# Values made tile by tile inside the last Sinkhorn iteration, with smaller changes in passes A and B, the projections and the scan

### Which function is being tuned?

```python
logits = jnp.einsum('bhqd,bhkd->bhqk', q, k) / jnp.sqrt(jnp.float32(D))   # q, k, v: x @ W + bias, 8 heads of 64
def body(_, la):
    la = la - logsumexp(la, axis=-1, keepdims=True)
    la = la - logsumexp(la, axis=-2, keepdims=True)
    return la
log_alpha = jax.lax.fori_loop(0, 20, body, logits)
out = jnp.einsum('bhqk,bhkd->bhqd', jnp.exp(log_alpha), v)
...
def step(h, inp):                       # the scan, 256 channels, 16 states
    dt_t, B_t, C_t, u_t = inp
    dA = jnp.exp(dt_t[:, :, None] * A)
    h = h * dA + (dt_t * u_t)[:, :, None] * B_t[:, None, :]
    y_t = jnp.einsum('bdn,bn->bd', h, C_t)
    return (h, y_t)
```

### What does the change do?

- The last iteration of a head makes one fresh tile (tile 0) instead of three, in an order of its own, with two logit buffers. VectorE scales each tile's values as soon as its factor is known, and TensorE adds the tile's values at once, in banks 6 and 7.
- In pass A ScalarE stores the projections of `qq` and `kk` two steps sooner, after steps 4, 8, 12 and 16.
- In pass B the row sums of two tiles are made together.
- The queries are evacuated in two halves, and only the key projection still waits for the output copy.
- In the scan one product covers both channel halves, the next state's input product stands ahead of this state's output product, and a scan's product waits on a semaphore for the pair of scans.

```diff
 FAST_FLOOR = 2.0 ** -110
-REFRESHED = [range(0, 3), range(3, 6), range(6, 9), range(9, 12), range(12, 15), range(13, 16)]
+REFRESHED = [range(0, 3), range(3, 6), range(6, 9), range(9, 12), range(12, 15), range(13, 16), range(0, 1)]
 LEAD = (0, 9, 10, 11) + 13 * (12,)
-PERIOD = len(REFRESHED)
+PERIOD = len(REFRESHED) - 1
+LAST = PERIOD
 SHARE = 4
-ORDERS = {3: "hhhfhfhhpphpfhph"}
-SUM_AFTER = {3: (8, 10, 10, 11)}
+ORDERS = {3: "hhhfhfhhpphpfhph", 1: "hhhfhhphhphphhhp"}
+SUM_AFTER = {3: (8, 10, 10, 11), 1: (3, 3, 3, 3)}
 SAFE_ROWSUM = 2.0 ** -9.5
...
         JOB_AFTER = (4, 8, 12, 16)
-        JOB_STORED_AFTER = (6, 10, 14, 18)
+        JOB_STORED_AFTER = (4, 8, 12, 16)
         V_AFTER = (20, 22, 24, 26)
...
         UNITS = [sum(len(units(v)) for v in range(u)) for u in range(PERIOD + 1)]
-        UNITS_PER_HEAD = FAST // PERIOD * UNITS[PERIOD] + UNITS[FAST % PERIOD]
+        UNITS_PER_HEAD = FAST // PERIOD * UNITS[PERIOD] + len(units(LAST))
         VECTOR_SUMS = NT - SHARE
...
                 pe.wait_ge(dup_ready, 6 * (n + 1))
-                pe.wait_ge(out_stored, n + 1)
                 for c in range(NC):
                     last = pe.matmul(banks[:, c, :], wqd[:, :, :].rearrange("p a d -> p (a d)"),
                                      xT[:, c * CH:(c + 1) * CH], start=True, stop=True)
-                last.then_inc(qd_made, 1)
+                    if c % 2:
+                        last.then_inc(qd_made, 1)
+                pe.wait_ge(out_stored, n + 1)
                 for c in range(NC):
...
             def pass_a(n):
-                pe.wait_ge(qd_stored, n + 1)
                 for m in range(2 * NT):
                     t, half = m // 2, m % 2
+                    if m < 2:
+                        pe.wait_ge(qd_stored, 2 * n + m + 1)
                     if m < 2:
...
                     last.then_inc(b_ready, 1)
-                    if half and t >= 2:
-                        pe.wait_ge(w_ready, wdone + t - 1)
-                        rowsum(t - 2, t == 2, False)
+                    if half and t >= 3 and t % 2:
+                        for j in (t - 3, t - 2):
+                            pe.wait_ge(w_ready, wdone + j + 1)
+                            rowsum(j, j == 0, False)
                 for j in (NT - 2, NT - 1):
...
-            def fresh_logits(i, done, lu, j, c):
+            def fresh_logits(i, done, lu, j, c, buffers):
                 if lu < NC:
                     pe.wait_ge(row_ready, NC * i + c + 1)
-                if lu >= 3:
-                    pe.wait_ge(unit_done, done + lu - 2)
-                pe.matmul(banks[:, 4 + lu % 3, :], kk[:, j * P:(j + 1) * P], qq[:, c * CH:(c + 1) * CH],
+                if lu >= buffers:
+                    pe.wait_ge(unit_done, done + lu - buffers + 1)
+                pe.matmul(banks[:, 4 + lu % buffers, :], kk[:, j * P:(j + 1) * P], qq[:, c * CH:(c + 1) * CH],
                           start=True, stop=True).then_inc(unit_ready, 1)
-            def iteration(i, done, wdone, u, last_iteration):
+            def values(j, first, last_one):
+                for c in range(NC):
+                    last = pe.matmul(banks[HD * (c % 2):HD * (c % 2) + HD, 6 + c // 2, :], vals[:, j, :],
+                                     expo[:, j, c * CH:(c + 1) * CH], start=first, stop=last_one)
+                return last
+
+            def iteration(i, done, wdone, u, n, last_iteration):
                 pe.wait_ge(urow_ready, i + 1)
...
                     for lu, (r, jj, c) in todo[LEAD[k]:LEAD[k + 1]]:
-                        fresh_logits(i, done, lu, jj, c)
-                    pe.wait_ge(w_ready, wdone + k + 1)
-                    if not last_iteration:
+                        fresh_logits(i, done, lu, jj, c, 2 if last_iteration else 3)
+                    if last_iteration:
+                        pe.wait_ge(v_scaled, NT * n + k + 1)
+                        last = values(j, k == 0, k == NT - 1)
+                    else:
+                        pe.wait_ge(w_ready, wdone + k + 1)
                         last = rowsum(j, k == 0, k == NT - 1)
-                if not last_iteration:
-                    last.then_inc(rowsum_ready, 1)
-
-            def values(n):
-                pe.wait_ge(v_scaled, n + 1)
-                for t in range(NT):
-                    for c in range(NC):
-                        last = pe.matmul(banks[HD * (c % 2):HD * (c % 2) + HD, c // 2, :], vals[:, t, :],
-                                         expo[:, t, c * CH:(c + 1) * CH], start=(t == 0), stop=(t == NT - 1))
-                last.then_inc(out_made, 1)
+                last.then_inc(out_made if last_iteration else rowsum_ready, 1)
...
                             i = n * FAST + q * PERIOD + u
-                            iteration(i, n * UNITS_PER_HEAD + q * UNITS[PERIOD] + UNITS[u], NT * (i + n + 1), u, False)
+                            iteration(i, n * UNITS_PER_HEAD + q * UNITS[PERIOD] + UNITS[u], NT * (i + n + 1), u, n, False)
                     i = n * FAST + FAST - 1
-                    iteration(i, n * UNITS_PER_HEAD + FAST // PERIOD * UNITS[PERIOD], NT * (i + n + 1), 0, True)
-                    values(n)
+                    iteration(i, n * UNITS_PER_HEAD + FAST // PERIOD * UNITS[PERIOD], NT * (i + n + 1), LAST, n, True)
         @block.scalar
         def _(act):
             def project(n):
                 act.wait_ge(bias_scaled, 3 * (n + 1))
-                act.wait_ge(qd_made, n + 1)
-                act.activation(qd[:, :], flat(banks, 0, NC), ACT.Identity, bias=bqd_scaled[:, :],
-                               scale=HD ** -0.5).then_inc(qd_stored, 1)
+                for half in range(2):
+                    columns = slice(2 * CH * half, 2 * CH * (half + 1))
+                    act.wait_ge(qd_made, 2 * n + half + 1)
+                    act.activation(qd[:, columns], flat(banks, 2 * half, 2), ACT.Identity, bias=bqd_scaled[:, :],
+                                   scale=HD ** -0.5).then_inc(qd_stored, 1)
...
-            def iteration(i, done, wdone, u):
+            def iteration(i, done, wdone, u, buffers):
                 group = slice(fresh_tiles(u)[0], fresh_tiles(u)[-1] + 1)
...
                     act.wait_ge(unit_ready, done + lu + 1)
-                    act.activation(expo[:, j, c * CH:(c + 1) * CH], banks[:, 4 + lu % 3, :], ACT.Exp,
+                    act.activation(expo[:, j, c * CH:(c + 1) * CH], banks[:, 4 + lu % buffers, :], ACT.Exp,
                                    bias=expbias[:, j:j + 1], accum_out=parts[:, r, c:c + 1]).then_inc(unit_done, 1)
...
                             i = n * FAST + q * PERIOD + u
-                            iteration(i, n * UNITS_PER_HEAD + q * UNITS[PERIOD] + UNITS[u], NT * (i + n + 1), u)
+                            iteration(i, n * UNITS_PER_HEAD + q * UNITS[PERIOD] + UNITS[u], NT * (i + n + 1), u, 3)
                     i = n * FAST + FAST - 1
-                    iteration(i, n * UNITS_PER_HEAD + FAST // PERIOD * UNITS[PERIOD], NT * (i + n + 1), 0)
+                    iteration(i, n * UNITS_PER_HEAD + FAST // PERIOD * UNITS[PERIOD], NT * (i + n + 1), LAST, 2)
                     act.wait_ge(out_made, n + 1)
                     act.wait_ge(out_free, n + 1)
-                    act.activation(outT[:, :, :].rearrange("p c n -> p (c n)"), flat(banks, 0, 2),
+                    act.activation(outT[:, :, :].rearrange("p c n -> p (c n)"), flat(banks, 6, 2),
                                    ACT.Copy, scale=1.0 / FAST_LIFT).then_inc(out_stored, 1)
...
-            def iteration(i, done, u):
+            def iteration(i, done, u, n, last_iteration):
                 dve.wait_ge(lnrow_ready, i + 1)
...
                     dve.reciprocal(w[:, j:j + 1], total[:, u % 2, j:j + 1]).then_inc(w_ready, 1)
+
+                def scale_values(k):
+                    how, j = tiles[k]
+                    dve.wait_ge(w_ready, NT * (i + n + 1) + k + 1)
+                    dve.tensor_scalar(vals[:, j, :], vals[:, j, :], FAST_LIFT, w[:, j:j + 1], ALU.mult,
+                                      ALU.mult).then_inc(v_scaled, 1)
...
                         inverse(k - 1)
+                    if last_iteration and k >= 2:
+                        scale_values(k - 2)
                 inverse(NT - 1)
+                if last_iteration:
+                    scale_values(NT - 2)
+                    scale_values(NT - 1)
...
                             iteration(n * FAST + q * PERIOD + u,
-                                      n * UNITS_PER_HEAD + q * UNITS[PERIOD] + UNITS[u], u)
-                    iteration(n * FAST + FAST - 1, n * UNITS_PER_HEAD + FAST // PERIOD * UNITS[PERIOD], 0)
-                    dve.wait_ge(w_ready, NT * ITERS * (n + 1))
-                    dve.tensor_scalar(wlift[:, :], w[:, :], FAST_LIFT, None, ALU.mult).then_inc(wlast_ready, 1)
-                    dve.wait_ge(wlast_ready, n + 1)
-                    dve.tensor_tensor(vals[:, :, :], vals[:, :, :],
```

(45 more changed lines are left out.)

### Where does the old version spend its time?

How to read it: one execution, slowest core, us unless ns; L and a number is a source line. 1 busy time by engine, 2 the same in 40 slices (tenths; PEclk the granted TensorE clock), 3 DMA queues, 4 the chain that set the end, 5 groups by cost and what they waited for, 6 DMA issues and landing times. The chain is left out here.

```text
span 13310.6 us, 179850 instructions
## 1 busy us (share of the span) xinstructions
PE 11782.1 (89%) x58882; PEld 3696.6 (28%) x58882; DVE 9960.1 (75%) x16538; ACT 7944.9 (60%) x14595; POOL 6065.8 (46%) x1899
## 2 busy tenths in 40 slices
PE   6666898989999898989899998989898999989897
PEld 2222322222222222222222222222222222222223
DVE  7777686877778686868777786868687777868684
ACT  2223475666667575756666675757566666757573
POOL 3322263644536262636445362626364453626262
PEclk6666899999999999999999999999999999999997
DMA  0000000000000000000000000000000000000001
GB/s 13 5 5 5 6 1 3 1 3 1 3 1 1 3 1 3 1 3 1 5 2 3 1 1 3 1 3 1 3 1 3 1 3 2 1 3 1 3 1 41
DMA packets 44101, 48.39 MB, mean 4 GB/s; under 512 B 14884, under 2 KB 35886, under 8 KB 41774
## 3 DMA queue, kind: packets, MB, share of 16 engines
q1 hardware_dynamic: 43094, 35.39, 0.9%
HBM read 20.70 MB, written 14.68 MB: 3 GB/s over the span
## 5 line engine op out<-in xcount | busy, mean ns | idle before, releaser
L540 DVE SCALAR_TENSOR_TENSOR f_expo<-f_expo,f_banks 128x2048 f32<-128x2048 f32 x2736 | 6193.6, 2272 | 325.1 <-ACT f_ub L408 324.6
L591 POOL TENSOR_TENSOR f_expo<-f_expo,f_ub 128x2048 f32<-128x2048 f32 x1216 | 5530.0, 4588 | 1966.4 <-ACT f_ub L408 1966.4
L299 PE MATMUL f_banks<-f_expo,f_w 128*1 128x512 f32 x38912 | 4430.8, 592 | 36.5 <-DVE f_w L494 36.5
L308 PE MATMUL f_banks<-f_qq,f_kk 128*128 128x512 f32 x7296 | 3729.5, 647 | 16.8 <-DVE f_qq L526 11.8
L413 ACT ACTIVATE f_expo<-f_expo,f_floor 128x2048 f32<-128x2048 f32 x1216 | 2428.1, 1998 | 605.0 <-POOL f_expo L591 604.8
L419 ACT ACTIVATE f_expo<-f_banks,f_expbias 128x512 f32<-128x512 f32 x3648 | 2494.7, 691 | 466.7 <-PE f_banks L308 340.3
L308 PEld LDWEIGHTS f_banks<-f_qq,f_kk 128*128 128x128 f32 x7296 | 1355.6, 200 | 2410.7 <-issue 1225.7
L587 POOL TENSOR_TENSOR f_expbias<-f_expbias,f_lntotal 128x3 f32<-128x3 f32 x304 | 59.7, 196 | 4092.4 <-ACT f_lntotal L400 4092.4
L299 PEld LDWEIGHTS f_banks<-f_expo,f_w 128*1 128x1 f32 x38912 | 859.2, 83 | 3365.6 <-issue 2429.4
L526 DVE TENSOR_TENSOR f_qq<-f_qq,f_lnrow 1x512 f32<-1x512 f32 x1216 | 847.0, 697 | 896.7 <-ACT f_lnrow L403 866.4
L286 PE MATMUL f_banks<-f_qq,f_kk 128*128 128x512 f32 x2048 | 1016.5, 632 | 61.6 <-ACT f_expo L393 34.8
(11 more groups left out here) (207 smaller groups left out, 6202.6 us busy)
## 6 DMA issues: line engine op xcount, KB each, us to landing
head_out<-f_outT SPq DMA_DIRECT2D x32, 256.0 KB, 3.2
o_heads_T<-head_out SPq DMA_DIRECT2D x8, 1024.0 KB, 10.5
m_x_tok<-in_x SPq DMA_DIRECT2D x8, 256.0 KB, 2.6
xn_T<-m_xnT SPq DMA_DIRECT2D x8, 256.0 KB, 2.0
partial<-m_fin SPq DMA_DIRECT2D x8, 256.0 KB, 2.2
f_xT<-xn_T SPq DMA_DIRECT2D x2, 1024.0 KB, 5.1
o_base<-partial SPq DMA_DIRECT2D x8, 256.0 KB, 3.4
out<-o_done SPq DMA_DIRECT2D x8, 256.0 KB, 2.3
```

The costliest lines, as they stand in the source:

```text
L299: last = pe.matmul(banks[32 * c:32 * c + 1, 7, :], w[:, j:j + 1], expo[:, j, c * CH:(c + 1) * CH], start=first, stop=last_one)
L308: pe.matmul(banks[:, 4 + lu % 3, :], kk[:, j * P:(j + 1) * P], qq[:, c * CH:(c + 1) * CH], start=True, stop=True).then_inc(unit_ready, 1)
L540: dve.scalar_tensor_tensor(out=expo[:, j, :], in0=expo[:, j, :], scalar=FAST_FLOOR, in1=flat(banks, 0, NC), op0=ALU.max, op1=ALU.mult, acc ...
L591: pool.tensor_tensor(expo[:, j, :], expo[:, j, :], ub[:, :], ALU.mult).then_inc(product_ready, 1)
```

### How long did it take before?

| what | value |
|---|---|
| time, median of 2 runs | 13303.16 us (13298.45 to 13307.87) |
| the profiled execution's own time | 13312.41 us |
| its span | 13310.6 us |
| busy: TensorE / VectorE / ScalarE / GpSimd | 11782.1 / 9960.1 / 7944.9 / 6065.8 us |
| mean granted TensorE clock | 0.919 of full |
| L540, a tile's product and sum on VectorE | x2736, 2272 ns each |
| L331, values on TensorE | x2048 records, 473.2 us busy, 224.5 us idle before it |
| L464 and L374, maximum and exponential of pass A | 299.8 and 312.0 us idle before them |
| L1316, the scan on VectorE | x256, 1304 ns each |
| output copies of the last heads (L443) | the first of three at 11697.5 us, the last at 13158.6 us |

### What was expected?

Limits assumed: serial VectorE then TensorE at a head's end, TensorE in pass B, VectorE in the scan. Savings of 260 + 130 + 16 + 32 + 58 = 496 us gave 12807 us; predicted 12810 us, range 12710 to 12920.

### Faster or slower?

Change in run time: -1.2%.

The changed kernel takes 13161.02 us (13159.13 to 13162.91), the kernel before 13303.16 us: a ratio of 0.9884 with a 95% interval of 0.9868 to 0.9900. By this ratio it is 1.2% faster, less than the 2% to which the forecast had given a chance of 0.95. The two medians lie 142 us (1.1%) apart, where 496 us were forecast.

A forecast was written before the change was run, and what follows sets the result against it.

The forecast's parts named there:

- values inside the last iteration: Head's end: VectorE's last iteration and TensorE's values overlap instead of running serially; 16 us saved per head, 260 us in sixteen.
- scan products for both halves, in the states: Scan: two products of 0.687 us become one of 1.22; 0.45 us per state, 128 states, 58 us saved.
- paired row sums in pass B: Pass B: seven visits fewer to row sums on TensorE save 2 us per head, 32 us.
- pass A's stores two steps sooner: Pass A: earlier stores open ScalarE's 2.24 us wait for four intervals and the first values; about 8 us per head, 130 us.
- earlier query projection: Query projection starts before the output copy ends; 1 us per head, 16 us saved.
- Scans stop waiting on each other's products: 0.45 us per state.: Scan, VectorE taken as the limit: one wide product and no scan waits on products; 128 states, 58 us.
- plus sixteen small scalings, about 29 us in all: Last iteration: VectorE has eleven full products instead of nine, 2.29 us each, and the scalings; about 29 us.
- 36 us after the first update: Last iteration: TensorE starts after about 7 us, has some 29 us of work, ends about 36 us after the first update.
- TensorE being the limit there: Pass B: TensorE sets the pace, so seven visits fewer, some 0.3 us each, save 2 us per head.
- The rival named with 13400 us: Small matmul bursts keep TensorE at 1.2 GHz, values take twice 29.41 us, pass A's gaps unchanged; chance of slower 0.01.

### Why was the prediction wrong?

The main cause: VectorE and GpSimd kept each other waiting in two of the parts that were to bring time, and in a third that the change left alone. With the scalings of the values moved from VectorE to ScalarE the kernel took 12961.3 us, and with GpSimd's additions held back until the next scans were done, and nothing else altered, 13070.08 us, against 13161.02 us. The forecast priced VectorE's instructions by their durations alone, as if nothing on GpSimd could touch them. Of 348 us missed, about 234 us are this (109 in the values, 87 in the states of the scan, 38 in the subtractions), 77 us are pass B with its paired row sums, 20 us lie between the groups of the scan, of which 6 us were traced to a wait, and 17 us are smaller sizes.

| part of the forecast | forecast, us | measured, us |
|---|---|---|
| values inside the last iteration | -260 | -151 (55.84 to 46.43 us, 16 heads) |
| scan products for both halves, in the states | -58 | +29 (82.5 to 86.1 us, 8 groups) |
| between the groups of states | 0 | +20 |
| row subtractions ahead of iteration 1 | 0 | +38 (13 instead of 4 heads at 4.2 us) |
| paired row sums in pass B | -32 | +45 (85.25 to 88.09 us, 16 heads) |
| pass A's stores two steps sooner | -130 | -109 (62.39 to 55.58 us, 16 heads) |
| earlier query projection | -16 | -20 |
| sum | -496 | -148 (spans 153 us apart) |

The head terms take the last head for all sixteen; the average head saved 12.6 us, and these terms add up to 12.3 us per head.

- **"Scans stop waiting on each other's products: 0.45 us per state."** This step failed. The wide products came out as forecast, 1.2 us for a pair, but the scan went from 1304 to 1715 ns and a state from 5.29 to 5.58 us. With two scans side by side and both GpSimd additions released as the first of them starts, scan, addition, scan and addition take turns. With the additions cut to 8 columns the adjacent scans took 1269 ns and a state 4.61 us; with full additions that wait until the next two scans are done, a state went from 5.58 to 4.83 us and the kernel gained 88 us. Moving VectorE's input product between the scans gained nothing, as the second addition then met the second scan. In the kernel before, narrow products lay between the scans: one of a state's two additions waited for a scan (1723 ns in the mean, 1.27 us alone), but the additions then ran beside the products, and the scans kept their 1304 ns. That order had a worth that the forecast did not price. The Trainium skill has the rule, in "SBUF — State Buffer", section "Who interferes with whom": a VectorE instruction with two SBUF inputs contends with a GpSimd instruction that reads SBUF, and the one that comes second blocks. The traces agree: the scan (two such inputs) waits, and the products with one operand in PSUM keep their 1.2 us.
- **VectorE with eleven full products "plus sixteen small scalings, about 29 us in all" in a last iteration.** This was the failed step of the largest term. A scaling takes 0.23 us when it runs free, but three of the sixteen took 2.35, 4.42 and 2.30 us, each until the running GpSimd product of 4.5 us was over. That is 8.4 us per head, with every later tile behind it, and 134 us in sixteen heads, more than the 109 us missed. With the scalings on ScalarE the last iteration fell from 46.4 to 37.7 us and the kernel from 13161 to 12961 us, 196 us by the ratios. The "36 us after the first update" of the forecast were 43.2 us (12963.14 to 13006.31), and with ScalarE's scaling 34.4. So the overlap of values and iteration was forecast rightly, and the blocking took back what was missed of it. A scaling has a single SBUF tensor as its input, and yet it waits: "VectorE: DVE Perf Modes", section "Mode 2×_2P", in the Trainium skill says that such an instruction can read its one tensor through both ports. The kernel's own rows agree: in the scan stage before, a scaling by a constant of 128x1024 (L1290) takes 693 ns, a product of two tensors of that size (L1302) 1225 ns.
- **"TensorE being the limit there", 2 us per head from seven visits fewer.** This is the saving forecast for making pass B's row sums in pairs, 32 us in all. It failed as to the limit, and so in sign. TensorE is busy for 79.41 of 85 us of pass B before the change, which looks like a limit, but a tile with a sum took the same 4.79 us as a tile without: the loop of logits, maximum, exponential and logits again through three buffers sets the pace, and a lone sum was free in it. A pair adds 0.67 us to every two tiles. With lone sums alone put back the kernel took 13047.9 us, 105 us less than changed by the ratios, and pass B fell from 87.6 to 82.8 us in the mean of the heads, 76 us in sixteen. That is more than the 45 us of the table, because lone sums took 85.2 us in most heads of the kernel before, at a granted clock of 0.96 in the last, and 82.7 us in the last head here, at 0.99. That gain, which the forecast did not have, hid part of what the pairs cost.
- **Nothing was forecast for the row subtractions.** They read two SBUF tensors, and stand ahead of iteration 1 in a race with the broadcasts that release GpSimd. After the change GpSimd won it in 13 of 16 heads instead of 4, at 4.2 us each. With GpSimd waiting for the subtractions, in one kernel with the other repairs, none was above 0.69 us.
- **Pass A.** The mechanism held: ScalarE's wait before the exponential fell from 2.24 us to 0.76 + 0.25 us for each stored projection, and the pass lost 6.8 us where 8 were forecast. The granted clock in the pass also rose, from 0.94 to 0.98 in the last head, and how much of the 6.8 us is that was not tried. The earlier query projection held too, 1.25 us for 1 us.
- The rival named with 13400 us, TensorE staying at 1.2 GHz through the values, is not what happened. The first two tiles did run at it, 3.67 us each, and later ones at 2.4 GHz, 22.54 us for the last thirteen. The two slow tiles stood within VectorE's waits.

The repairs of all four places together took 12803.86 us. That this lies a few us from the forecast does not make the forecast right; it shows that what it left out is about what was missing, with 64 us of the parts' sum not found again. That the two numbers are so close is in part luck: the repaired kernel has lone sums in pass B and no long subtraction in any head, and the forecast had neither.

### What carries over to other kernels?

Before an instruction is added to VectorE, or its order there is changed, look up what GpSimd runs at that moment and which operands both read: two on-chip-memory tensors, or a plain scaling of one, can wait as long as GpSimd's whole instruction (here 4.42 of 4.5 us), and an order that keeps the two apart is worth keeping. A VectorE duration read in a quiet stretch is no price for a busy one. And an engine that is 90% busy is not thereby the limit: if a tile with an extra instruction takes no longer than a tile without it, that instruction already lies in a gap, and gathering such instructions can push them out of it.

### What did the runs show of the hardware?

- A scaling of 128x64 on VectorE took 0.23 us alone and 4.42 us behind a GpSimd product of 128x2048.
- The waiting goes both ways: a GpSimd addition of 128x512 took 1.25 us alone and 2.18 us with a scan ahead of it, and the record's length includes the wait, without any idle time shown. In a profile this looks like a slower instruction, not like a wait.
- Of a scan and an addition recorded within 0.01 us of each other, the addition on GpSimd went first, in all 112 such places of one run.
- A faster TensorE made the kernel slower in one place: with broadcasts of 1.18 us instead of 2.09 us GpSimd started sooner, and one row subtraction of VectorE took 4.9 us instead of 0.69; of 32 heads, the 17 in which GpSimd's product was ahead of that subtraction had it long, and the other 15 had not.
